# One list of 63 expert tiles that adds into the output, and another order of loads before it

### Which function is being tuned?

```python
x = x + cross_attention(layernorm(x), ctx_768)          # 16 heads, bq bk bv bo
y = layernorm(x)
logits = y_norm @ centroids_norm.T + y @ w_route.T
gates = softmax(top 2 of 8 logits)
h = gelu(y @ w1[e] + b1[e])                             # 512 -> 256, per expert
x = x + sum over e of gates[e] * (h @ w2[e] + b2[e])    # 256 -> 512
```

### Which lines change?

The two lists become one, sorted by expert, in which a token's first and second choice stand as separate entries: (7168 + 8 x 127) / 128 rounded down is 63 tiles. The residual `x1` is stored into `out`, and every tile adds its rows there by an indirect DMA with an add. A token may stand in tiles of two experts, so an add waits on `safe`: SyncE reads, for each tile, four counts that VectorE has worked out from the table (`need`), waits until the output buffers' semaphores have them, and lets the add go; only the first tile of an expert needs more than what the ring gives. The rows of `xn` are stored twice, each copy with the gate of one choice behind it, so the gather brings the gate with the row. There are six gather buffers and four output buffers. Besides, the last sequence's residual is loaded into another tile (`x_ln`) four groups before the end of attention, its bias is added earlier, the loads of the expert weights are put in another order around the last group's maximum, and their splits are dealt out over other groups.

```diff
-HALF_TILES = (B * NQ + E * (P - 1)) // P
-TILES = 2 * HALF_TILES
-LC = HALF_TILES + 1
+TILES = (2 * B * NQ + E * (P - 1)) // P
+LC = TILES + 1
 DUMP = B * NQ
 W_PIECES = 2 * E
-XG, YO = 5, 3
+XG, YO = 6, 4
 CHUNK = 8
 CHUNKS = TT // CHUNK
-WIDE = D + 8
+WIDE = D + 4
 MASKED = -1e30
 GAP_STEP = 8
...
                 def load_res(b):
+                    if b == B - 1:
+                        wait_full(sp, "xT1", b)
+                        sp.dma_start(x_ln[0:QP, :, :], xv[b]).then_inc(last_in, 16)
+                        return
                     if b:
-                        sp.wait_ge(xn_out, 16 * b)
+                        sp.wait_ge(xn_out, 32 * b)
                         wait_full(sp, "yT1", b - 1)
                     sp.dma_start(x_res[0:QP, :, :], xv[b]).then_inc(res_in, 16)
...
                 def store_x1(b):
                     for qt in range(QT):
                         wait_free(sp, f"O{qt}", b)
-                    sp.dma_start(x1v[b], x_res[0:QP, :, :]).then_inc(x1_out, 16)
+                    sp.dma_start(x1v[b], residual_of(b)[0:QP, :, :]).then_inc(x1_out, 16)
 
                 def store_xn(b):
                     sp.wait_ge(yn_done, QT * (b + 1))
-                    sp.dma_start(xnv[b], x_res[0:QP, :, :]).then_inc(xn_out, 16)
+                    for i in range(2):
+                        sp.dma_start(xnv[b, i], x_res[0:QP, :, :]).then_inc(xn_out, 16)
...
-                    if g == GROUPS:
-                        sp.wait_ge(s_full, 12 * GROUPS)
-                        load_pieces(E, 2 * E)
                     if 0 <= g + 1 < GROUPS:
                         stack_q(g + 1)
                         stack_k(g + 1)
                     if t == 0 and 0 <= b - 2 < B:
                         store_xn(b - 2)
-                    if t == 0 and 1 <= b - 1 < B:
+                    if t == 0 and 1 <= b - 1 < B - 1:
                         load_res(b - 1)
+                    if g == GROUPS - NG:
+                        load_res(B - 1)
+                    if g == GROUPS - 1:
+                        sp.wait_ge(s_full, 12 * (GROUPS - 1))
+                        load_pieces(E, E + 2)
+                    if g == GROUPS:
+                        sp.wait_ge(zeroed, 1)
+                        sp.wait_ge(b1_hi, 1)
+                        sp.dma_start(b1_hl[0:1, :, :].bitcast(F32), b1_th[:, :].bitcast(F32)).then_inc(b1_both, 16)
+                        sp.wait_ge(b1_lo, 1)
+                        sp.dma_start(b1_hl[1:2, :, :].bitcast(F32), b1_tl[:, :].bitcast(F32)).then_inc(b1_both, 16)
+                        sp.wait_ge(s_full, 12 * GROUPS)
+                        load_pieces(E + 2, 2 * E)
...
                     if g == GROUPS - 2:
                         wait_full(sp, "K1", GROUPS - 1)
-                        load_pieces(0, E)
-                        sp.dma_start(b1_s[:, :], b1).then_inc(eb_in, 16)
+                        load_pieces(0, 3)
                     if 0 <= g + 1 < GROUPS:
                         put_max(g + 1)
-                    if g == GROUPS:
...
-                sp.wait_ge(x1_out, 16 * B)
-                sp.wait_ge(xn_out, 16 * B)
+                    if g == GROUPS - 2:
+                        sp.dma_start(b1_s[:, :], b1).then_inc(eb_in, 16)
+                        load_pieces(3, E)
                 sp.wait_ge(route, 15)
-                sp.dma_start(by_token[:, :, D:WIDE], gate8[0:QP, :, :]).then_inc(gate_out, 16)
-                sp.wait_ge(table_done, 2)
+                for i in range(2):
+                    sp.dma_start(gates_of[i], gate4[0:QP, :, i, :]).then_inc(gate_out, 16)
+                sp.wait_ge(table_done, 1)
                 sp.dma_start(b2_all[:, :, :], b2.rearrange("(a e) n -> a e n", a=1).broadcast_to([P, E, D])
                              ).then_inc(b2_in, 16)
+
+                sp.wait_ge(need_done, 1)
+                for i in range(1, TILES):
+                    counts = [sp.value_load(need[0:1, n, i:i + 1], min_val=16, max_val=16 * (TILES + 1)) for n in range(YO)]
+                    for n in range(YO):
+                        sp.wait_ge(added[n], counts[n])
+                    sp.sem_inc(safe, 1)
+                sp.wait_ge(x1_out, 16 * B)
                 for n in range(YO):
-                    sp.wait_ge(added[n], 16 * len(range(n, TILES, YO)))
+                    sp.wait_ge(added[n], 16 * (len(range(n, TILES, YO)) + 1))
...
+                    if b == B - 1:
+                        pool.wait_ge(last_in, 16)
+                    else:
+                        pool.wait_ge(res_in, 16 * (b + 1))
                     for qt in range(QT):
-                        x = x_res[0:QP, qt, :]
+                        x = residual_of(b)[0:QP, qt, :]
                         pool.tensor_tensor(out=x, in0=x, in1=bo_s[0:QP, :], op=ALU.add).then_inc(bo_added, 1)
...
+                def after(g):
+                    if g == GROUPS - 3:
+                        add_bo(B - 1)
+                    if g != GROUPS:
...
                     if i >= XG:
                         pool.wait_ge(t_full, i - XG + 1)
                         pool.wait_ge(y_done, i - XG + 1)
-                    pool.indirect_dma_start(out=xg[:, i % XG, 0:WIDE], out_offset=None, in_=halves,
-                                            in_offset=bass.IndirectOffsetOnAxis(ap=column(table_x, i), axis=0)
+                    pool.indirect_dma_start(out=xg[:, i % XG, :], out_offset=None, in_=rows,
+                                            in_offset=bass.IndirectOffsetOnAxis(ap=table_x[:, i:i + 1], axis=0)
                                             ).then_inc(g_in[i % XG], 16)
 
                 def add_rows(i):
                     pool.wait_ge(y_done, i + 1)
-                    pool.indirect_dma_start(out=halves,
-                                            out_offset=bass.IndirectOffsetOnAxis(ap=column(table_a, i), axis=0),
-                                            in_=y_out[:, i % YO, :], in_offset=None,
-                                            compute_op=ALU.add).then_inc(added[i % YO], 16)
-
-                def gather_sum(i):
-                    pool.indirect_dma_start(out=xg[:, i % XG, WIDE:2 * WIDE], out_offset=None, in_=halves,
-                                            in_offset=bass.IndirectOffsetOnAxis(ap=column(table_a, i), axis=0)
-                                            ).then_inc(a_in[i % XG], 16)
...
-                def put_rows(i):
-                    pool.wait_ge(y_done, i + 1)
+                    if i:
+                        pool.wait_ge(safe, i)
                     pool.indirect_dma_start(out=out[:, :],
-                                            out_offset=bass.IndirectOffsetOnAxis(ap=column(table_t, i), axis=0),
-                                            in_=y_out[:, i % YO, 0:D], in_offset=None, bounds_check=DUMP - 1,
-                                            oob_is_err=False).then_inc(added[i % YO], 16)
-
-                pool.wait_ge(dump_out, 16 * YO)
-                pool.wait_ge(pad_out, 16)
-                pool.wait_ge(gate_out, 16)
+                                            out_offset=bass.IndirectOffsetOnAxis(ap=table_t[:, i:i + 1], axis=0),
+                                            in_=y_out[:, i % YO, :], in_offset=None, bounds_check=DUMP - 1,
+                                            oob_is_err=False, compute_op=ALU.add).then_inc(added[i % YO], 16)
+
+                pool.wait_ge(zeroed, 3)
+                for n in range(YO):
+                    pool.dma_start(rows[2 * DUMP + n:2 * DUMP + n + 1, :], zero[n:n + 1, :]).then_inc(added[n], 16)
+                for n in range(YO):
+                    pool.wait_ge(added[n], 16)
+                pool.wait_ge(gate_out, 32)
                 pool.wait_ge(x1_out, 16 * B)
-                pool.wait_ge(xn_out, 16 * B)
+                pool.wait_ge(xn_out, 32 * B)
                 pool.wait_ge(table_done, 1)
                 for i in range(XG):
                     gather(i)
-                pool.wait_ge(table_done, 2)
-                for i in range(HALF_TILES):
-                    gather(i + XG)
+                for i in range(TILES):
+                    if i + XG < TILES:
+                        gather(i + XG)
                     add_rows(i)
-                for n in range(YO):
-                    pool.wait_ge(added[n], 16 * len(range(n, HALF_TILES, YO)))
-                gather_sum(HALF_TILES)
-                for i in range(HALF_TILES, TILES):
-                    if i + 1 < HALF_TILES + XG:
-                        gather_sum(i + 1)
-                    if i + XG < TILES:
-                        gather_both(i + XG)
-                    put_rows(i)
...
-                    act.wait_ge(x1_out, 16 * (b + 1))
+                    if b < B - 1:
+                        act.wait_ge(x1_out, 16 * (b + 1))
+                    else:
+                        act.wait_ge(xn_out, 32 * b)
+                        wait_full(act, "yT1", b - 1)
```

(151 more changed lines are left out.)

152 lines of the change are left out of this document (58 added, 94 removed).

### What did one profiled run look like?

The page is one execution under the profiler, slowest core; times in us unless marked ns, Lnnn a source line. Parts: engine busy times, 40 slices in busy tenths (PEclk is TensorE's granted clock), DMA queues, the critical chain, the costliest instruction groups (busy, mean ns, idle before and its releaser), DMA issues.

```text
span 1694.4 us, 32972 instructions
## 1 busy us (share of the span) xinstructions
PE 1554.1 (92%) x11709; PEld 1272.1 (75%) x11709; DVE 1053.0 (62%) x1528; ACT 936.6 (55%) x2048; POOL 1088.6 (64%) x947
## 2 busy tenths in 40 slices
PE   4899999999999999999999999999996538998997
PEld 4677787878778777777787878777874328887886
DVE  6556666676666666666666676666664574444664
ACT  4456666656656665666666666656663403553332
POOL 3366767676667777676767666767765524766553
PEclk9999999999999999999999999999998658999999
DMA  7555657676666676765657676756566416887663
GB/s 193 97 83 99 121 94 136 99 131 99 131 105 122 107 128 102 128 112 103 121 100 134 99 132 100 135 95 129 93 102 156 160 26 144 146 141 155 209 205 112
DMA packets 111501, 206.91 MB, mean 122 GB/s; under 512 B 19967, under 2 KB 48799, under 8 KB 111216
## 3 DMA queue, kind: packets, MB, share of 16 engines
q1 hardware_dynamic: 95584, 160.18, 51.7%
q0 software_dynamic: 15760, 44.63, 11.3%
HBM read 75.60 MB, written 35.00 MB: 65 GB/s over the span
## 4 chain that ended last, share of the span: by engine, by line
PE 80%; ACT 4%; DVE 4%; DMA 4%; POOL 3%; issue 3%; SPq 2%; DVEq 0%; POOLq 0%; ACTq 0%
PE M L314 11%; PE S L1547 11%; PE M L315 11%; PE M L316 11%; PE X L1524 10%; PE O L1563 10%; ACT pr L781 2%; PE M L1574 2%; PE X L1791 1%; PE X L1790 1%; PE X L1792 1%; DMA xg<-rows_d,table_t 1%; POOL psum_p L478 1%; PE M L1811 1%; PE M L1809 1%
## 5 line engine op out<-in xcount | busy, mean ns | idle before, releaser
L1061 DVE TENSOR_REDUCE mx<-X 112x1 f32<-112x752 f32 x512 | 480.5, 938 | 356.0 <-PE X L1524 353.9
L478 POOL TENSOR_TENSOR psum_p<-psum_p,pr 125x896 f32<-125x896 f32 x256 | 541.9, 2117 | 177.0 <-ACT pr L781 153.8
L781 ACT ACTIVATE pr<-S 125x448 f32<-125x448 f32 x768 | 395.1, 544 | 228.2 <-PE S L1547 220.2
L1547 PEld LDWEIGHTS S<-qst,kst 128*125 128x125 f32 x1536 | 235.0, 189 | 118.9 <-issue 56.9
L1547 PE MATMUL S<-qst,kst 128*125 128x224 f32 x1536 | 287.5, 291 | 33.0 <-ACT pr L781 19.5
L1524 PE MATMUL X<-kh_s,q_own 128*112 128x376 f32 x1024 | 272.3, 347 | 8.2 <-DVE mx L1061 8.0
L475 POOL TENSOR_TENSOR psum_p<-pr 125x896 f32<-125x896 f32 x64 | 135.5, 2117 | 103.7 <-ACT pr L781 103.7
L1563 PE MATMUL O<-pr,v 125*32 125x224 f32 x3072 | 188.6, 364 | 1.9 <-ACT pr L781 1.9
L1524 PEld LDWEIGHTS X<-kh_s,q_own 128*112 128x112 f32 x1024 | 154.2, 177 | 47.8 <-issue 26.5
L462 POOL TENSOR_TENSOR ctx_l<-ctx_r,ctx_h 128x750 fp32r<-128x750 f32 x48 | 85.4, 1812 | 76.1 <-ACT ctx_h L696 76.1
L314 PE MATMUL M<-ctx_h,wk_h 128*128 128x376 f32 (+1 forms) x384 | 129.4, 337 | 0.0
(11 more groups left out here) (217 smaller groups left out, 3189.4 us busy)
## 6 DMA issues: line engine op xcount, KB each, us to landing
kst<-kh_s SPq DMA_DIRECT2D x128, 375.0 KB, 7.5
kst<-kl_s SPq DMA_DIRECT2D x64, 375.0 KB, 10.4
ctx_r<-ctxT SPq DMA_DIRECT2D x48, 375.0 KB, 12.2
qst<-qh_s SPq DMA_DIRECT2D x128, 112.0 KB, 2.8
rows_d<-x_res SPq DMA_DIRECT2D x32, 448.0 KB, 10.8
w_l<-w SPq DMA_DIRECT2D x16, 512.0 KB, 9.2
x_ln<-x SPq DMA_DIRECT2D x16, 448.0 KB, 11.1
x_res<-x SPq DMA_DIRECT2D x16, 448.0 KB, 3.5
```

The source lines that it names most:

```text
L478: pool.tensor_tensor(out=total, in0=total, in1=tiles[half], op=ALU.add).then_inc(sum_step, 1)
L781: act.activation(pr[0:KP, (3 * g + p) % 2, j, :, :], S[0:KP, n % SB, 0:2 * NQ].rearrange("p (i n) -> p i n", i=2), ACT.Exp).then_inc(exp_d ...
L1061: dve.tensor_reduce(mx[0:QP, u:u + 1], X[0:QP, :, 0:HALF[0][1]], AX.XY, ALU.max).then_inc(max_done, 1)
L1547: last = pe.matmul(S[0:KP, n % SB, NQ * h:NQ * (h + 1)], kst[:, i, j, o:o + KP], qst[:, i, j, :], start=True, stop=True)
```

### How fast was the old version?

| what | value |
| --- | --- |
| time, median of 3 runs | 1693.15 us (1690.98 to 1694.99) |
| the profiled execution: time, span | 1696.22 us, 1694.4 us |
| PE busy | 1554.1 us (92%) |
| VectorE, ScalarE, GpSimd busy | 1053.0, 936.6, 1088.6 us |
| granted TensorE clock, mean | 0.961 |
| DMA bytes | 206.91 MB, mean 122 GB/s |

### What did the forecast say?

The prediction took TensorE to pace the tile loop at 3.9 to 4.0 us a tile; its terms, -27 - 6 - 5 - 13 + 5 + 4 = -42 us, gave about 1651 us, range 1634 to 1668.

### Faster or slower?

The kernel now needs 2.8% less time.

The changed kernel takes 1646.41 us, median of 4 runs (1645.48 to 1648.43), against 1694.07 us for the kernel before beside it: the ratio is 0.9722, with a 95% interval of 0.9703 to 0.9741, so 47.7 us less. The profiled execution has a span of 1646.6 us, 47.8 us under the 1694.4 us of before.

What follows compares the result with a forecast made beforehand.

Steps and rivals of the forecast that it cites:

- the loop: Tile loop behind the turn from attention to experts: TensorE paces it; 27 us and 6 us saved, 4 us lost.
- the turn: From attention to experts, ahead of the tile loop: 5 us saved on the last group's maximum, 13 on the last residual.
- seven tiles fewer: Tile loop: each tile is full work whatever its padding, so 63 tiles in place of 70 save 27 us.
- The barrier: Between the loop's two halves: 5.49 us landing and 3.75 us pause go; buffers cover part, so 6 us saved.
- The holds at changes of expert: Tile loop: seven adds wait for the one before to land; deeper buffers hide most, 4 us lost in all.
- the earlier maximum: In the turn: the last group's maximum queues behind three weight loads, not eight, saving about 5 of 9.2 us.
- the last residual's early load: In the turn: loading it long before saves 13 us of TensorE's 19.9 us wait.
- The first gather: At the loop's start: gathers wait for the whole table, so one landing of 5.31 us shows, counted as 5 lost.
- The rival: Tile loop: seven holds of 6 us stall GpSimd's queue, and 12 us more: about 1700 us; slower at 0.04.
- The gate writes: Ahead of the loop: the small writes, now two, delay the first gather; part of the slower case, about 1700 us.

### Why was the prediction right, and where its terms were not?

The forecast was 1651 us, 42 us less, and it came to 1646.4, 47.7 us less. Direction and size were right; that the total is nearer than its terms is luck, since the loop gave more (41.7 us against 29) and the turn less (11.8 against 18).

**The main cause: seven tiles fewer.** The forecast was 7 x 3.9 = 27 us, since TensorE sets the pace and a tile is full work whatever its padding. Undisturbed tiles lie 3.60 us apart in both traces, so the count is worth 25.2 us, and with seven empty tiles put back the kernel took 1675.3 us in place of 1646.4: 28.9 us (27.0 us between the two profiled executions), the largest single part of the 47.7. The average of 3.9 to 4.0 us a tile that the forecast used has waits in it that belong to other terms.

**The barrier: 6 us forecast, 9.1 us measured.** The term was mis-sized. Two tiles at the barrier took 10.35 and 5.96 us in place of 3.60. The sum on VectorE waited 8.00 us for the gathered residual, and behind it in VectorE's order stood the split of a coming tile's rows, for which TensorE waited 6.3 us. The forecast added one add's landing and the pause behind it (9.2 us) and then took a third off for buffers that cover part; they did not. That 9.2 and 9.1 agree is chance, since the landing counted was not the last add's: that one was issued at 1547.91 and landed at 1552.80, which is most of the pause, and the first gather behind it took another 3.34 us, which the forecast left out.

**The holds at changes of expert: 4 us of cost forecast, at most 1.5 us measured, and a gain of 7.4 us that was not forecast.** At each of seven changes of expert an add waits until the adds of the expert before have landed. The changed loop loses 1.5 us in all against 3.60 us a tile, 7.4 us less than the steps behind late gathers, away from the barrier, cost before. With five gather buffers in place of six the kernel took 1659.3 us, 12.9 us more: there the held add keeps the gather behind it in GpSimd's queue, and TensorE waits for it. What makes the hold nearly free, with the sixth buffer, is where it stands. With the same wait in front of ScalarE's scaling the kernel took 1676.2 us, 29.8 us more, 4.3 us for each of seven waits. That is also how the barrier of before cost more than a landing hidden elsewhere: it stood in front of VectorE's sum. The Trainium skill, "DMA: Bandwidth & Descriptors", Rules for kernel authors, asks that an accumulating DMA wait for the semaphore of an earlier one to the same bytes; no run here shows what happens without it, and the traces show only what that wait costs at either place.

**The turn: 18 us forecast, 11.8 us measured, and for another reason.** The forecast gave 5 us to the earlier maximum and 13 to the last residual's early load. The maximum's term was mis-sized by what it leads to: PE's longest wait for it fell from 9.2 to 1.4 us, and the last group's first scores started 6.9 us earlier, but its output projection started 1.4 us later (1334.88 against 1333.48). By the traces two things took most of it: 2.3 us of constants that GpSimd now makes ahead of that group's sums (not tried apart), and five weight splits on VectorE ahead of the last reciprocal, which also slow the sums beside them. With these splits moved behind the reciprocal, four sums took 8.77 us in place of 10.36 and the projection started 5.9 us earlier, some 2 us of that from attention's end. The time stayed within its noise (1645.0 us).

The residual's step is the one that failed: TensorE's wait of 19.9 us was not mainly the load. The forecast counted the 13.21 us that GpSimd stood still ahead of the bias add as part of that wait, but the gap, which was the load, ran beside the last output projection, and only its last 0.8 us lay in the wait. By the two traces, the last residual add came only 2.1 us earlier: before, the load and the bias held it 3.4 us behind the end of the projection, and the projection now ends 1.2 us later. The larger parts of the 12.0 us by which the last transpositions moved are 3.0 us of constants that GpSimd no longer makes in between, 5.6 us of its small steps at full speed, and 1.2 us of a store that ScalarE no longer waits for. The 5.6 us are VectorE's doing: before, ten splits ran beside those steps, and after they wait for them. With that wait taken out the kernel took 1650.3 us, from the variance to the ranking it was 15.3 us in place of 11.0, and GpSimd's first step lasted 4.71 us in place of 0.23, as long as the four splits (4.62 us). The early residual load alone was not run; its 2.1 us rest on the traces.

The Trainium skill, "SBUF — State Buffer", SBUF: two separate sides, states that VectorE and GpSimd share one port pair under an exclusive lock, held for a whole instruction, and that a VectorE operation with two SBUF inputs takes it against a GpSimd one that reads SBUF. The trace agrees, and goes further: a 0.23 us step was shut out for four instructions in a row (4.71 us).

**The first gather: 5.31 us forecast, 7.7 us measured.** From the ranking to the first tile it is 7.7 us longer. The gathers start when the one table is there, and the first lands 7.29 us after its issue, where the median in the loop is 4.3 us; before, it landed 3.9 us after its issue, while the second list's table was made. The traces suggest a reason for the length, which no run tests: the 2 MB load of the second bias is now issued 0.85 us ahead of the first gather and landed at 1402.78, just before it (1403.19), where before it was issued 11 us behind.

Behind the last bias add the kernel is 2.0 us shorter; that was not forecast, and no run says why.

The rival, holds that stall GpSimd's queue without slack (1700 us), was real at one buffer less, if smaller (12.9 us in all), and the condition in it, no slack to recover, is what the sixth buffer removes. The gate writes, its other half, did not delay the first gather: the later of the two landed at 1373.3, 22 us before the table was done.

### What carries over to other kernels?

Where one engine paces a loop of equal tiles, count the tiles first: each one taken away, empty or full, is worth about its undisturbed step (3.60 us here). A wait that must be there costs by its place: put it on the queue that runs ahead of the pacing engine, with a buffer to spare (the sixth here), and not in front of an engine that the pace waits for. When work is moved into a gap, look at which engines share it: a split of 1.2 us put beside another engine's small steps can cost more than it fills.

### What was not expected of the hardware?

- VectorE's splits (128 x 1024, two operands in SBUF) took 1.2 us each alone and 3.1 us each where they ran wholly beside GpSimd's 125 x 896 sums, which themselves went from 2.1 to 2.9 us; a step of GpSimd of 0.23 us took 4.71 us beside four of them in a row, and about 1.05 us each beside ten of them in the kernel before.
- An add into DRAM of 128 rows of 2 KB lands 5.2 us (median) after its issue and holds GpSimd 1.59 us to issue; a gather of as many rows lands after 4.3 us and holds it 0.99 us. The Trainium skill, "DMA: Bandwidth & Descriptors", Anatomy of one DMA, gives a fit of 2.0 us plus bytes over 436 GB/s for a DMA that GpSimd issues; that would be an estimate of 2.6 us for these 262 KB, and both measured landings are longer, so the measurements decide.
- SyncE, reading four counts from SBUF for each tile and waiting on each, let a held add go about 0.9 us after the landing (landed at 1438.95, issued at 1439.85 in the run with five gather buffers); it never showed as a limit of the loop at 3.60 us a tile.
